# Ternary roundings moved to ScalarE, clippings to GpSimd, and five queues reordered, in a gated cross-attention and ternary feed-forward block

**Profiler page.** How to read it: one execution, slowest core, us unless ns; L and a number is a source line. 1 busy time by engine, 2 the same in 40 slices (tenths; PEclk the granted TensorE clock), 3 DMA queues, 4 the chain that set the end, 5 groups by cost and what they waited for, 6 DMA issues and landing times.

```text
span 154.7 us, 3421 instructions; the slowest of 8 cores (151.2 to 154.7 us)
## 1 busy us (share of the span) xinstructions
PE 128.9 (83%) x1298; PEld 95.3 (62%) x1298; DVE 119.9 (78%) x256; ACT 83.2 (54%) x177; POOL 71.8 (46%) x76
## 2 busy tenths in 40 slices
PE   4907987899998968998986979998755899999991
PEld 4907974568443746656552837554322799989991
DVE  0547869977899878889999989999968858995211
ACT  3006989985456973565788847875511147641000
POOL 2024360300100328988998999024297899300000
PEclk9995599999999999999999999999999689999999
DMA  4899999998659679913300000200001000001111
GB/s 104 170 229 257 396 299 405 186 385 240 171 101 336 201 218 332 252 45 108 165 0 4 0 2 0 64 0 0 6 0 40 20 4 0 6 0 34 30 30 30
DMA packets 5896, 18.82 MB, mean 122 GB/s; under 512 B 1246, under 2 KB 2142, under 8 KB 4856
## 3 DMA queue, kind: packets, MB, share of 16 engines
q1 hardware_dynamic: 5880, 18.61, 41.4%
HBM read 15.06 MB, written 0.46 MB: 100 GB/s over the span
## 4 chain that ended last, share of the span: by engine, by line
PE 36%; DVE 19%; issue 13%; POOL 13%; ACT 12%; DMA 4%; SPq 1%; POOLq 0%; DVEq 0%; ACTq 0%
PE ps_fill L511 21%; POOL wk_parts L367 5%; DVE row_max L930 4%; DMA work<-ctx_in 4%; PE ps_fill L724 4%; ACT work L806 3%; POOL w_raw L390 3%; POOL wk_parts L377 3%; PE ps_pv L666 2%; PE ps_score L619 2%; PE ps_exp L647 2%; DVE w_raw L401 2%; ACT values L776 2%; DVE wk_parts L377 2%; ACT x_normed L824 2%
## 5 line engine op out<-in xcount | busy, mean ns | idle before, releaser
L930 DVE TENSOR_REDUCE row_max<-ps_score 112x2 f32<-112x750 f32 x32 | 29.9, 933 | 5.2 <-PE ps_score L619 5.0
L806 ACT ACTIVATE work<-ps_exp 125x448 f32<-125x448 f32 x48 | 23.8, 544 | 14.1 <-PE ps_exp L647 7.2
L390 POOL TENSOR_SCALAR w_raw<-w_raw,inverse_scale 128x1024 int32<-128x1024 f32 x16 | 25.4, 1592 | 6.6 <-DVE inverse_scale L967 6.6
L367 POOL TENSOR_TENSOR wk_parts<-work 125x224 f32<-125x224 f32 x23 | 19.6, 869 | 10.8 <-DVE wk_parts L377 6.4
L511 PE MATMUL ps_fill<-ctx_t,wk_parts 128*128 128x375 f16 x96 | 17.2, 324 | 1.8 <-DVE wk_parts L921 1.2
L511 PE MATMUL ps_fill<-wv_parts,ctx_t 128*125 128x256 f16 x144 | 18.1, 275 | 0.0
L824 ACT ACTIVATE x_normed<-w_raw 128x1024 f32<-128x1024 f32 x16 | 16.8, 1051 | 0.4
L647 PE MATMUL ps_exp<-q_stack,k_stack 100*128 100x224 f16 x96 | 14.7, 262 | 2.3 <-issue 1.3
L511 PEld LDWEIGHTS ps_fill<-wv_parts,ctx_t 128*125 128x125 f16 x144 | 15.6, 136 | 1.6 <-issue 1.6
L511 PE MATMUL ps_fill<-w_raw,work 128*112 128x256 f16 x128 | 14.2, 273 | 0.3 <-ACT k_stack L838 0.3
L619 PE MATMUL ps_score<-k_stage,q_stage 32*112 32x375 f16 x64 | 11.7, 361 | 3.1 <-DVE row_max L930 2.9
(11 more groups left out here) (120 smaller groups left out, 217.9 us busy)
## 6 DMA issues: line engine op xcount, KB each, us to landing
w_raw<-w1t SPq DMA_DIRECT2D x4, 1024.0 KB, 23.1
w_raw<-w2t SPq DMA_DIRECT2D x4, 1024.0 KB, 7.3
k_stack<-k_stage SPq DMA_DIRECT2D x24, 93.8 KB, 3.8
w_raw<-w_k SPq DMA_DIRECT2D x2, 512.0 KB, 11.6
w_raw<-w_q SPq DMA_DIRECT2D x2, 512.0 KB, 13.1
w_raw<-w_v SPq DMA_DIRECT2D x2, 512.0 KB, 16.9
w_raw<-w_o SPq DMA_DIRECT2D x2, 512.0 KB, 16.3
work<-ctx_in SPq DMA_DIRECT2D x3, 224.0 KB, 3.9
```

Source lines behind the costliest of these rows:

```text
L367: on.tensor_tensor(folds[:, i % PROBS, :], probs[:, i % PROBS, 0:NQ], probs[:, i % PROBS, NQ:2 * NQ], ALU.add).then_inc(step_done["fold", ...
L390: done = on.tensor_scalar(frm.bitcast(I32), frm, scale, 0.0, ALU.mult, ALU.add)
L806: on.activation(probs[:, i % PROBS, :], ps_exp[0:KR, i % 3, 0:2 * NQ], ACT.Exp, scale=EXP_SCALE).then_inc(exp_done, 1)
L930: on.tensor_reduce(row_max[:, c, t, s, 2 * pair:2 * pair + 2], ps_score[0:HQ, :, 0:KH], AX.X, ALU.max) \
```

**Old kernel.**

| | before |
|---|---|
| median of 3 runs | 157.87 us (157.2 to 159.19) |
| profiled execution: its time, its span | 156.46 us, 154.7 us |
| busy over the span: PE, DVE, ACT, POOL | 83%, 78%, 54%, 46% |
| busy from 60 to 80 us: PE, DVE, ACT, POOL | 18.51, 18.34, 12.04, 18.81 us of 20 |
| busy from 80 to 100 us: PE, DVE, ACT, POOL | 16.92, 18.58, 14.56, 16.32 us of 20 |
| busy from 100 to 120 us: PE, DVE, ACT, POOL | 14.72, 17.43, 8.68, 10.81 us of 20 |
| busy from 130 to 140 us: PE, DVE, ACT, POOL | 9.63, 9.97, 5.96, 2.96 us of 10 |
| granted TensorE clock, 116 to 120, 120 to 124, 124 to 128 us | 9, 6, 8 tenths of full speed or more |

**Task.**

```python
def quantize(W):
    gamma = mean(abs(W))
    return clip(round(W / (gamma + 1e-5)), -1.0, 1.0)

# D = 512, 16 heads of 32, 224 queries, 750 keys, F = 2048
q = layer_norm(layernorm(x), gq, betq);  c = layer_norm(ctx, gkv, betkv)
Q, K, V = q @ Wq + bq, c @ Wk + bk, c @ Wv + bv
A = softmax(Q K^T * 32 ** -0.5)              # per head
x = x + tanh(g_xattn) * ((A V) @ Wo + bo)
h = relu(layernorm(x) @ quantize(W1).T + b1)
x = x + tanh(g_ffn) * (h @ quantize(W2).T + b2)
```

**Change tried.** The bodies of the steps are untouched; the five lists are new. `round` 0 and 2 to 15 move from POOL to ACT. `clip` 2, 3, 4, 5, 6, 10 and 14 move from DVE to POOL. From POOL to DVE come folds 5, 6, 7, 9, 13, 16, 17, 19, 23, 25, 29 and 30, additions (`acc`) 4, 6 and 10, and the trailing part `cx_lo.3`; folds 2, 14, 15, 37, 40 and `acc.19` go the other way. Three leading weight parts (`w_hi` 7, 8, 11) move from ACT to DVE, `w_hi.6`, `xx_hi.3` and `q_hi.0` from DVE to ACT, and `xx_hi.2` from POOL to DVE. On PE the three runs of 12 idle products that keep it going (`busy`) are gone, and one run of 12 (`warm.3`) stands ahead of the turning `yt.0`. The DMA issues have a new order.

```diff
--- before.py
+++ after.py
@@ -56,57 +56,57 @@
 SHIFT = 24.0
 
 SP_STEPS = """
-    ctx.0 ctx.1 cols.0 ctx.2 ctx.3 ctx.4 w.0 x.0 w.1 w.2 w.3 w.4 gates.0 ff.0 w.5 ff.1 rows.0 ff.2 w.6 ff.3 ks.0 ff.4
-    w.7 qs.0 ff.5 ff.6 ks.1 ff.7 bo.0 b2.0 store.0 store.1 store.2 store.3
+    ctx.0 cols.0 ctx.1 ctx.2 ctx.3 ctx.4 w.0 x.0 w.1 w.2 w.3 w.4 ff.0 gates.0 w.5 rows.0 ff.1 ff.2 w.6 ks.0 ff.3 ff.4
+    qs.0 w.7 ff.5 ff.6 ff.7 ks.1 bo.0 b2.0 store.0 store.1 store.2 store.3
 """
 
 PE_STEPS = """
-    warm.0 cx.0 cx.1 cx.2 cx.3 warm.1 cx.4 cx.5 busy.3 cx.6 k.0 cx.7 k.1 k.2 k.3 xx.0 xx.1 xx.2 k.4 k.5 gate.0 xx.3
-    k.6 k.7 q.0 q.1 score.0 q.2 score.1 q.3 score.2 k.8 score.3 k.9 k.10 score.4 k.11 score.5 k.12 score.6 k.13
-    score.7 k.14 score.8 k.15 score.9 v.0 mr.0 score.10 v.1 score.11 expo.0 expo.1 expo.2 score.12 busy.0 expo.3
-    expo.4 score.13 expo.5 thr.0 score.14 v.2 score.15 expo.6 expo.7 v.3 score.16 expo.8 expo.9 pv.0 score.17 mr.1
-    expo.10 pv.1 score.18 expo.11 expo.12 expo.13 score.19 v.4 score.20 v.5 score.21 expo.14 v.6 expo.15 score.22 pv.2
-    score.23 expo.16 v.7 expo.17 score.24 expo.18 pv.3 score.25 expo.19 expo.20 expo.21 score.26 expo.22 pv.4 mr.2
-    expo.23 score.27 v.8 score.28 expo.24 v.9 expo.25 score.29 expo.26 expo.27 expo.28 expo.29 score.30 pv.5 v.10
-    expo.30 expo.31 score.31 v.11 pv.6 thr.1 expo.32 expo.33 expo.34 mr.3 expo.35 pv.7 op0.0 expo.36 expo.37 expo.38
-    pv.8 expo.39 expo.40 expo.41 expo.42 expo.43 expo.44 pv.9 expo.45 op1.0 op0.1 expo.46 expo.47 pv.10 pv.11 op0.2
-    op0.3 op1.1 op1.2 op1.3 yt.0 busy.5 f1.0 f1.1 f1.2 yt.1 f1.3 f1.4 f1.5 f1.6 f1.7 f2.0 f2.1 f2.2 f2.3
+    warm.0 cx.0 cx.1 cx.2 cx.3 warm.1 cx.4 cx.5 cx.6 cx.7 k.0 k.1 k.2 k.3 xx.0 xx.1 k.4 k.5 xx.2 xx.3 gate.0 k.6 k.7
+    q.0 q.1 score.0 q.2 score.1 q.3 score.2 k.8 k.9 score.3 k.10 score.4 k.11 score.5 k.12 score.6 k.13 score.7 k.14
+    score.8 k.15 score.9 score.10 v.0 score.11 mr.0 v.1 score.12 expo.0 expo.1 expo.2 score.13 expo.3 thr.0 expo.4
+    expo.5 expo.6 score.14 v.2 score.15 v.3 score.16 expo.7 expo.8 pv.0 score.17 expo.9 pv.1 score.18 expo.10 mr.1
+    expo.11 score.19 v.4 score.20 expo.12 v.5 score.21 expo.13 v.6 score.22 expo.14 expo.15 pv.2 score.23 expo.16
+    expo.17 v.7 expo.18 expo.19 score.24 expo.20 pv.3 mr.2 score.25 expo.21 pv.4 score.26 expo.22 expo.23 score.27 v.8
+    score.28 v.9 expo.24 expo.25 score.29 expo.26 expo.27 expo.28 score.30 expo.29 pv.5 v.10 expo.30 expo.31 score.31
+    v.11 pv.6 expo.32 expo.33 expo.34 expo.35 mr.3 pv.7 op0.0 thr.1 expo.36 expo.37 expo.38 expo.39 pv.8 expo.40
+    expo.41 expo.42 op0.1 expo.43 expo.44 pv.9 expo.45 expo.46 expo.47 pv.10 pv.11 op0.2 op0.3 op1.0 op1.1 op1.2 op1.3
+    warm.3 yt.0 f1.0 f1.1 f1.2 yt.1 f1.3 f1.4 f1.5 f1.6 f1.7 f2.0 f2.1 f2.2 f2.3
 """
 
 ACT_STEPS = """
-    norm.0 cx.0 cx.1 cx_hi.1 cx.2 w_hi.0 cx.3 cx_hi.0 w_hi.1 norm.1 cx_hi.3 cx_hi.2 cx.4 w_hi.3 cx.5 w_hi.2 cx.6 cx.7
-    cx_hi.4 w_hi.4 w_hi.5 norm.2 k_hi.0 norm.3 cx_hi.6 k_hi.1 xx.0 xx.1 w_hi.7 xx.2 k_hi.2 xx.3 sum.0 sum.1 tanh.0
-    k_hi.3 w_hi.9 q_hi.1 w_hi.8 q_hi.2 sum.2 q_hi.3 w_hi.11 k_hi.4 k_hi.5 sum.3 sum.4 k_hi.6 sum.5 k_hi.7 sum.6 sum.7
-    mr.0 sum.8 v.0 expo.0 expo.1 expo.2 expo.3 expo.4 expo.5 expo.6 v.1 expo.7 expo.8 mr.1 expo.9 expo.10 expo.11
-    expo.12 expo.13 v.2 sum.9 expo.14 expo.15 sum.10 expo.16 sum.11 o.0 expo.17 sum.12 expo.18 expo.19 expo.20 expo.21
-    expo.22 v.3 mr.2 expo.23 sum.13 sum.14 expo.24 expo.25 expo.26 expo.27 o.1 expo.28 v.4 expo.29 expo.30 sum.15
-    expo.31 o.2 v.5 expo.32 expo.33 expo.34 expo.35 mr.3 expo.36 expo.37 expo.38 expo.39 expo.40 expo.41 expo.42
-    expo.43 o.3 expo.44 o.4 o.5 expo.45 expo.46 expo.47 o.6 o.7 yt.0 f1.0 f1.1 yt.1 f1.2 f1.3 f1.4 f1.5 f1.6 f1.7
+    norm.0 cx.0 cx.1 cx.2 cx_hi.1 w_hi.0 cx_hi.0 cx.3 cx_hi.3 w_hi.1 norm.1 cx_hi.2 w_hi.2 cx.4 cx.5 w_hi.3 cx_hi.4
+    w_hi.4 cx.6 w_hi.5 cx.7 norm.2 k_hi.0 norm.3 cx_hi.6 w_hi.6 xx.0 k_hi.1 xx.1 k_hi.2 xx.2 tanh.0 xx.3 xx_hi.3
+    w_hi.9 k_hi.3 sum.0 q_hi.0 sum.1 q_hi.1 q_hi.2 sum.2 sum.3 q_hi.3 k_hi.4 sum.4 k_hi.5 sum.5 k_hi.6 sum.6 k_hi.7
+    sum.7 mr.0 v.0 expo.0 expo.1 expo.2 expo.3 expo.4 expo.5 round.0 sum.8 round.2 v.1 expo.6 expo.7 round.5 expo.8
+    sum.9 mr.1 expo.9 expo.10 expo.11 round.7 round.4 v.2 expo.12 expo.13 round.6 expo.14 sum.10 expo.15 expo.16
+    expo.17 o.0 sum.11 expo.18 expo.19 expo.20 expo.21 v.3 round.3 sum.12 mr.2 expo.22 sum.13 expo.23 expo.24 expo.25
+    expo.26 expo.27 sum.14 v.4 expo.28 sum.15 expo.29 expo.30 o.1 expo.31 v.5 o.2 expo.32 expo.33 expo.34 expo.35 mr.3
+    o.3 expo.36 expo.37 expo.38 expo.39 expo.40 expo.41 expo.42 o.4 expo.43 round.11 o.5 expo.44 expo.45 expo.46
+    expo.47 round.14 round.9 round.10 o.6 round.8 o.7 round.12 round.15 yt.0 round.13 f1.0 f1.1 f1.2 yt.1 f1.3 f1.4
+    f1.5 f1.6 f1.7
 """
 
 DVE_STEPS = """
-    cols.0 bn.0 pick.0 bn.1 bn.2 ag.0 refine.0 norm.0 bn.3 bn.4 bn.5 ag.1 refine.1 w_lo.0 bn.6 norm.1 w_lo.1 cx_lo.0
-    cx_lo.1 bn.7 ag.2 w_lo.2 w_lo.3 refine.2 cx_lo.4 cx_hi.5 w_lo.4 cx_lo.5 cx_hi.7 k_lo.0 cx_lo.7 cx_lo.6 w_lo.5
-    k_lo.1 w_hi.6 w_lo.6 k_lo.2 xx_lo.2 w_lo.7 xx_lo.0 xx_hi.3 xx_lo.1 xx_lo.3 w_hi.10 k_lo.3 q_hi.0 q_lo.0 max.0
-    q_lo.1 max.1 q_lo.2 max.2 q_lo.3 w_lo.8 gate.0 max.3 k_lo.4 max.4 w_lo.9 max.5 k_lo.5 max.6 w_lo.10 max.7 w_lo.11
-    k_lo.6 max.8 top.0 k_lo.7 max.9 max.10 w_lo.12 max.11 tot.0 w_lo.13 max.12 max.13 thr.0 max.14 w_lo.14 max.15
-    top.1 max.16 fold.2 max.17 clip.0 max.18 fold.8 fold.10 max.19 w_lo.15 max.20 acc.8 fold.12 acc.5 max.21 fold.11
-    acc.11 max.22 fold.14 take.0 max.23 take.1 max.24 fold.15 max.25 fold.18 top.2 acc.17 o_lo.0 max.26 acc.18 max.27
-    fold.22 acc.16 acc.19 fold.20 max.28 acc.21 max.29 acc.23 clip.1 acc.20 fold.27 max.30 take.2 take.3 max.31 acc.30
-    tot.1 top.3 o_lo.1 acc.28 fold.31 acc.29 clip.2 fold.33 fold.32 acc.31 fold.34 o_lo.2 fold.35 acc.33 acc.34 acc.35
-    acc.32 thr.1 clip.3 take.4 take.5 fold.39 fold.40 fold.43 fold.41 o_lo.3 fold.42 fold.37 acc.42 clip.4 acc.41
-    o_lo.4 clip.5 acc.43 fold.45 acc.40 o_lo.5 fold.47 fold.46 take.6 o_lo.6 take.7 op.0 st2.0 clip.6 o_lo.7 refine2.0
-    norm2.0 op.1 clip.7 yt_lo.0 st2.1 clip.8 refine2.1 f1_hi.0 norm2.1 clip.9 f1_hi.1 yt_lo.1 clip.10 f1_lo.0 clip.11
-    f1_lo.1 f1_hi.2 clip.12 clip.13 f1_lo.2 clip.14 clip.15 f1_hi.3 f1_hi.4 f1_lo.3 f1_lo.4 f1_hi.5 f1_lo.5 f1_hi.6
-    f2.0 f1_hi.7 f1_lo.6 f2.1 f1_lo.7 f2.2 f2.3
+    pick.0 cols.0 bn.0 bn.1 bn.2 ag.0 refine.0 norm.0 bn.3 bn.4 bn.5 ag.1 refine.1 w_lo.0 bn.6 norm.1 cx_lo.1 w_lo.1
+    cx_lo.0 bn.7 cx_lo.3 w_lo.2 ag.2 w_lo.3 refine.2 cx_hi.5 cx_lo.4 cx_lo.5 w_lo.4 cx_hi.7 k_lo.0 cx_lo.7 cx_lo.6
+    w_lo.5 k_lo.1 w_lo.6 k_lo.2 xx_lo.0 w_hi.7 xx_hi.2 w_lo.7 xx_lo.1 xx_lo.2 xx_lo.3 w_hi.8 k_lo.3 w_lo.8 q_lo.0
+    max.0 q_lo.1 max.1 q_lo.2 w_lo.9 w_hi.10 max.2 q_lo.3 gate.0 max.3 k_lo.4 max.4 w_hi.11 max.5 k_lo.5 max.6 w_lo.10
+    max.7 k_lo.6 max.8 w_lo.11 max.9 k_lo.7 max.10 top.0 w_lo.12 max.11 w_lo.13 max.12 tot.0 max.13 thr.0 max.14
+    fold.5 max.15 w_lo.14 max.16 top.1 acc.4 max.17 fold.7 fold.6 max.18 fold.8 acc.6 max.19 w_lo.15 fold.10 max.20
+    fold.11 acc.8 acc.11 max.21 acc.5 acc.10 fold.9 fold.12 max.22 take.0 max.23 take.1 top.2 max.24 fold.13 fold.17
+    max.25 acc.17 fold.16 max.26 clip.0 max.27 fold.18 acc.16 fold.19 acc.18 max.28 fold.22 acc.21 max.29 fold.20
+    fold.23 o_lo.0 acc.20 acc.23 max.30 take.2 take.3 acc.28 max.31 fold.27 fold.31 fold.25 o_lo.1 top.3 fold.29
+    acc.31 acc.29 fold.30 tot.1 fold.33 clip.1 fold.32 fold.35 acc.30 acc.32 acc.35 fold.34 acc.33 acc.34 o_lo.2
+    o_lo.3 thr.1 take.4 take.5 fold.42 fold.43 fold.39 o_lo.4 fold.41 acc.43 acc.41 o_lo.5 acc.42 fold.45 acc.40
+    fold.46 fold.47 take.6 o_lo.6 take.7 op.0 st2.0 o_lo.7 refine2.0 norm2.0 clip.7 op.1 yt_lo.0 st2.1 clip.8
+    refine2.1 f1_hi.0 norm2.1 clip.9 yt_lo.1 f1_hi.1 f1_hi.2 f1_lo.0 f1_lo.1 clip.13 clip.11 clip.12 f1_hi.3 f1_lo.2
+    clip.15 f1_hi.4 f1_lo.3 f1_lo.4 f2.0 f1_hi.5 f1_hi.6 f1_hi.7 f1_lo.5 f2.1 f1_lo.6 f1_lo.7 f2.2 f2.3
 """
 
 POOL_STEPS = """
-    pow.0 norm.0 pow.1 norm.1 cx_lo.2 cx_lo.3 pow.2 xx_hi.1 xx_hi.2 xx_hi.0 w_hi.12 w_hi.15 w_hi.13 fold.1 fold.0
-    w_hi.14 round.0 round.1 fold.3 fold.5 fold.4 acc.4 fold.6 acc.6 fold.7 acc.10 acc.7 fold.9 acc.9 round.2 round.3
-    round.4 fold.16 fold.13 fold.17 round.5 fold.21 fold.19 round.6 fold.23 acc.22 round.7 fold.24 fold.25 fold.28
-    fold.26 fold.29 fold.30 round.8 fold.36 fold.38 fold.44 round.9 round.10 xb.0 xb.1 pow2.0 round.11 x2b.0 round.12
-    pow2.1 round.13 round.14 x2b.1 round.15
+    pow.0 norm.0 pow.1 norm.1 cx_lo.2 pow.2 xx_hi.1 xx_hi.0 w_hi.13 w_hi.12 w_hi.14 fold.0 fold.1 fold.2 fold.4 fold.3
+    w_hi.15 acc.7 acc.9 round.1 clip.4 fold.15 fold.14 fold.21 clip.3 acc.19 acc.22 fold.24 clip.2 fold.28 fold.26
+    fold.38 fold.36 fold.37 fold.40 fold.44 clip.5 clip.6 xb.0 xb.1 pow2.0 x2b.0 pow2.1 clip.14 x2b.1 clip.10
 """
 
 
```

**Estimate beforehand.** VectorE and TensorE together were taken to bound attention. Savings of 1.2 (attention), 1.0 (its end), 0.8 (feed-forward) and 0.2 us (idle products less clock) sum to 3.2 us off 157.87, so 154.7 us, between 151.8 and 158.3.

**After the run.** Change in run time: -5.0%.

| | before | after |
|---|---|---|
| median | 158.03 us (157.2 to 159.19, 4 runs) | 150.06 us (149.66 to 150.4, 4 runs) |
| ratio, with its 95% interval | | 0.9495 (0.9442 to 0.9547) |
| profiled execution: its time, its span | 156.46 us, 154.7 us | 149.66 us, 147.9 us |
| busy over the span: PE, DVE, ACT, POOL | 83%, 78%, 54%, 46% | 86%, 76%, 66%, 29% |

A forecast was written before the change was run, and what follows sets the result against it.

The forecast's parts named there:

- What bounds attention: Attention stage: VectorE and TensorE bound it together; TensorE waited for sums of probabilities, many queued on GpSimd behind roundings of 1592 ns.
- room for the roundings: ScalarE, 60 to 73% busy in attention, takes 15 roundings at 1051 ns, about 15.8 us, eight of them inside attention.
- The gain in attention: Attention: 1.2 us saved, from waiting that can close against added VectorE load, and about 1.7 us less load behind the last row maximum.
- VectorE's load up to the last row maximum: Attention up to the last row maximum: VectorE's load rises by about 2.5 us, against 5.2 us of waiting that can close.
- The moved folds: VectorE in attention: a net nine more folds and additions at 379 ns each, 3.4 us.
- idle time of 5.2 us before the row maxima: VectorE ahead of the 32 row maxima in attention: idle 5.2 us until TensorE had written scores, waiting that can close.
- The fold behind the last exponential: End of attention: a GpSimd fold finished at 111.13 us, the last exponential at 108.72; two clippings gone from VectorE save 1.0 us.
- The feed-forward stage: Feed-forward stage: VectorE full with clippings of 879 ns, second product about 1.1 us later than TensorE alone could; 0.8 us saved.
- The last products: End of the kernel: the last 14.17 us of products stay as they are.
- The clock and the 12 idle products: Ahead of the first feed-forward product: moving idle products before the turning saves 0.6 us, a lower clock costs 0.4; net 0.2.
- The way to the other side: In-order queues: three roundings ahead of the last attention lift, folds on busy VectorE, low clock; 159.5 us; chance 0.10 slower.

**Why the prediction was wrong.**

**The main cause of the 5%.** It is no single move. The largest part, 4.3 of the 6.8 us between the two profiled executions, lies in attention: without roundings on GpSimd, VectorE's folds and small steps run faster, and its busy time up to the last row maximum fell from 37.2 to 33.2 us although it did eight more folds and additions. VectorE also loses seven clippings; and the new orders turn the freed time into a shorter chain, where the old ones turned much of it into waits. The roundings moved alone brought 3.2 of those 4.1 us of busy time (34.1 us), and yet little time, as the end of attention grew by 0.9 us. The runs bound each part: the roundings alone gave 1.3% (155.6 us), roundings and clippings in the old lists also 1.35%; with one stretch at the end of attention reordered as well, 3.2% (151.85 us). The last 1.9% came with the folds moved from GpSimd to VectorE together with the remaining new orders: the changed kernel with the folds on their old engines took 152.56 us, and the moved folds beside the old lists of TensorE, ScalarE and the DMA issues took 156.09. From the other end, the changed kernel with only the roundings put back was 3.6% slower than before (163.5 us), and with only the clippings put back it kept 2.3 of the 5%.

**What bounds attention: the right engine, the wrong path.** The prediction said that TensorE waited for sums of probabilities, many of them queued on GpSimd behind roundings. Before, from 56 to 98 us, TensorE's products waited 0.3 us for a sum from GpSimd and 1.2 us for one from VectorE, against 2.5 us for row maxima. The roundings did their harm mainly beside VectorE, whose folds they slowed. They also did it in the queue once the rest was changed: with the roundings put back the exponentials waited 11.8 us, 5.2 of them for a fold on GpSimd, against 3.3 us in the changed kernel (and 14.1 us before, 1.5 of them for a GpSimd fold). ScalarE had room for the roundings, as said; they took 1.16 us each, not 1.05.

**The gain in attention: the term that failed.** It was put at 1.2 us from the first logits to the last exponential; it measured 54.87 - 50.56 = 4.3 us, less 0.65 us for a later start. The step that failed stands behind it: VectorE's load up to the last row maximum was to rise by about 2.5 us, and it fell by 4.1 us. Three things were missed.

- The moved folds were charged to VectorE at 379 ns each, 3.4 us for a net nine of them. But VectorE's folds had taken 453 and 529 ns beside a busy GpSimd. With the roundings alone moved they took 384 and 418 ns. Up to the last maximum it did 22 of them in 10.7 us before and 30 in 10.8 us after: eight more for nothing. The price of 379 ns came from three folds behind 108 us, and it was right for after, but not for before. The Trainium skill bears on it in "SBUF — State Buffer", section "SBUF: two separate sides": a VectorE instruction with two SBUF inputs and a GpSimd instruction that reads SBUF lock a shared pair of ports against each other for a whole instruction. The trace agrees: two folds of 0.69 us together took 1.99 us beside clippings on GpSimd, while the row maxima, which read one input from PSUM, took 933 ns before and after.
- The idle time of 5.2 us before the row maxima was read as what could close. On the slowest core it stayed, at 5.5 us; on three cores at full clock it closed by 0.5 to 0.9 us. The stage shrank because VectorE's rows between the maxima did. The slowest core even lost time to a stretch at 1.2 GHz from 59.1 to 62.5 us, which the kernel before did not have: cores without it took 36.5 to 37.2 us up to the last row maximum, this one 38.2.
- The end of attention held a loop: a lift on ScalarE behind an exponential, VectorE's trailing part waiting for the lift, a fold behind that, and the next exponential waiting for the fold. In the old lists, with roundings and clippings moved, reordering that stretch alone brought 155.2 us down to 151.85. The diff showed it (o.3 moves ahead of exponential 36, fold 37 leaves the queue behind o_lo.3), and in the profile before ScalarE had been idle for 1.64 us when it began an exponential at 108.17 us, for a fold on VectorE.

**The fold behind the last exponential: misread.** The prediction took 108.72 us as the end of the last exponential and 1.0 us as the saving. Three more ran until 110.57 us, and the fold on GpSimd started 0.47 us later:

```profile
108.17 0.54 ACT L806 ACTIVATE work<-ps_exp 125x448 f32<-125x448 f32 x1 [1.64 <-DVE wk_parts L367]
...
109.17 1.40 ACT L806 ACTIVATE work<-ps_exp 125x448 f32<-125x448 f32 x3
```

```profile
111.04 1.30 POOL L367 TENSOR_TENSOR wk_parts<-work 125x224 f32<-125x224 f32 x1 [5.05 <-DVE wk_parts L377]
```

The stretch from there to the first residual sum gained 0.60 us. The two clippings were the right ones: with all seven put back, these two and a third ahead of them, the stretches on either side of the last exponential grew by 1.4 us each on a core at full clock, and the second by 2.2 us where the clock fell.

**The feed-forward stage: about right.** VectorE's clippings there were put at 0.8 us. From the start of the first product to that of the second it gained 1.51 us, of which 0.79 us are the first 96 products at the full clock (5.67 against 4.88 us) and 0.7 us the rest. With the clippings put back that stretch took 0.9 us more, near the 0.8 us of the prediction. The last products stayed at 14.2 us, as said.

**The clock and the 12 idle products: the sign was wrong.** The new place of the 12 idle products was to save 0.6 us, and 0.4 us were given back for a lower clock because TensorE would be idle just ahead of its first real product. The fall was there before and went away: every core was at 1.2 GHz for some of 112 to 126 us before, and none after. On core 0 that is 1.49 - 0.83 = 0.66 us of the idle products and 0.79 us of the first products, 1.45 us of the 6.8. The place of the idle products has no part in it: with them put back the kernel took 150.45 us, every core stayed at 2.4 GHz from 94 us to the last products, and the stretch ahead of the first product took 5.20 us against 5.21. What changed is the work at the end of attention, which has shorter gaps now: TensorE's last three waits for VectorE ahead of the first product's turned tile were 1.51, 1.86 and 0.71 us and are 1.34, 0.61 and 0.23. That the shorter gaps hold the clock up is inferred from these traces, and no run varied the gaps alone. Cores of one kernel can differ: with roundings and clippings moved in the old lists, four fell and four did not.

**The way to the other side** did not come: ScalarE stood idle for 0.24 and 0.49 us ahead of two of its last lifts, waiting for VectorE, so the three roundings ahead of them had fitted.

**Left open:** which steps of the new orders of TensorE, ScalarE and the DMA issues make the moved folds pay; why three cores now fall to 1.2 GHz at about 59 us; and what the new start does. The first logits came 0.65 us later on core 0, and 1.8 us later by the medians of the eight cores (55.8 against 54.1 us).

**What to carry to other kernels.**

Where engines run fixed lists, a move of work and a new order are one change: time taken off an engine shows only if no wait loop between two lists swallows it, so look for the loop (A waits for B's step, which stands behind a step that waits for A) before you price the move. Price a VectorE instruction with two SBUF inputs by its duration in the stretch where it runs: beside a busy GpSimd it was up to 40% longer here, and moving GpSimd's work away made eight more of them free. A gap ahead of a dense stretch of TensorE may cost more than its length: here the granted clock had fallen behind such gaps, and the first products took 0.79 us longer for it. Read the clock of every core over the whole span, as a new order can also bring a low stretch elsewhere, here at 59 us on three cores.

**What was not expected of the hardware.**

- VectorE's folds (two SBUF inputs, 125 x 224, f32) took 380 ns where GpSimd was busy for 17.7 of 38.2 us, and 453 and 529 ns beside its roundings, where it was busy for 37.5 of 41.5 us. Small steps suffered too: a `shift` of 112 x 8 with one input took 824 ns beside the roundings, and 172 ns with the roundings moved and all else as before; GpSimd's own additions of that size took 1142 ns before, from 56 to 111 us, and 738 ns after.
- Putting 4.8 us of clippings back on VectorE brought spells at 1.2 GHz on seven of eight cores, on one of them a mean granted clock of 0.61 over 6 us, though TensorE's list was untouched.
- Taking work off GpSimd and VectorE can bring such a spell as well as remove one: the changed kernel lost the one at about 120 us on all eight cores and has a new one at about 59 us on three.
